# Graph attention with residual and layer norm: paired loads of x, a VectorE finish for two graphs, and new orders and banks

## The edit

The first part loads two graphs' `x` in one transfer into two double tiles, where four single tiles had one transfer each. The second part gives graphs 14 and 15 their last step on VectorE, as (y - mean) * inverse deviation in one pass; GpSimd then makes no shift for them and ScalarE does not normalise them. The third part writes new orders for all five engines and new tables of banks. The work of TensorE is the same. The long orders are cut here to their beginning and end.

```diff
 QK_BANK = ((0, 1, 2, 3, 0, 1),
-           (3, 0, 1, 3, 0, 1),
-           (3, 0, 1, 3, 0, 1),
-           (2, 3, 0, 2, 3, 0),
-           (1, 0, 1, 0, 2, 1))
-V_BANK = (2, 0, 1, 3, 0, 1, 3, 0, 3, 3, 0, 1, 3, 1, 3, 2)
-O_BANK = (2, 2, 2, 1, 2, 3, 0, 1, 0, 1, 2, 1, 3, 1, 0, 3)
-Y_BANK = (3, 3, 2, 3, 1, 2, 2, 0, 2, 0, 3, 0, 3, 2, 1, 2)
-PT_BANK = ((3, 1, 2, 3), (1, 0, 2, 1))
+           (2, 3, 0, 1, 2, 1),
+           (2, 1, 3, 2, 1, 3),
+           (0, 3, 2, 1, 3, 2),
+           (1, 2, 2, 3, 1, 2))
+V_BANK = (3, 0, 3, 2, 3, 1, 0, 2, 0, 2, 0, 3, 1, 2, 3, 2)
+O_BANK = (0, 0, 1, 1, 3, 1, 0, 1, 0, 1, 0, 1, 3, 1, 0, 3)
+Y_BANK = (2, 3, 2, 3, 1, 3, 2, 3, 2, 3, 0, 2, 0, 2, 2, 1)
+PT_BANK = ((0, 3, 1, 3), (1, 0, 3, 1))
...
-            def load_x(t):
-                if t >= RING:
-                    sp.wait_ge(y_done, t - RING + 1)
-                sp.dma_start(x_sb[t % RING][:, :], x[t, :, :]).then_inc(x_loaded[t % RING], 16)
+            def load_x(pair):
+                if pair >= 2:
+                    sp.wait_ge(y_done, 2 * (pair - 1))
+                sp.dma_start(x_sb[pair % 2][:, :, :], x[2 * pair:2 * pair + 2, :, :].rearrange("g p c -> p g c"))\
+                    .then_inc(x_loaded[pair % 2], 16)
...
             def store(t):
-                sp.wait_ge(out_done, t + 1)
+                if t < LAST_TURNED:
+                    sp.wait_ge(out_done, t + 1)
+                else:
+                    sp.wait_ge(last_out_done, t - LAST_TURNED + 1)
...
-            load_weights(7); load_adj(1)
-            for k in range(0, 4):
-                load_x(k)
-            load_xT(2, 0); load_xT(2, 1); move_graph(0); move_graph(1); load_adj(2); move(1); load_xT(3, 0)
...
+            load_weights(7); load_adj(1); load_x(0); load_x(1); load_xT(2, 0); load_xT(2, 1); move_graph(0)
+            move_graph(1); move(1); load_adj(2); load_xT(3, 0); load_xT(3, 1); move(2); load_x(2); store(0)
...
         @block.tensor
             for r in range(0, 6):
                 project_qk(0, r)
-            bias_v(0, 0); scores(0)
-            for r in range(0, 3):
+            project_qk(1, 0); scores(0)
+            for r in range(1, 5):
                 project_qk(1, r)
-            scores(1)
-            for r in range(3, 6):
-                project_qk(1, r)
-            project_qk(2, 0); scores(2)
+            scores(1); bias_v(0, 0); bias_v(1, 1); project_qk(1, 5); project_v(0); project_qk(2, 0); scores(2)
...
             for r in range(0, 3):
-                transpose_probs(15, r)
-            for k in range(12, 15):
-                attend(k)
-            bias_o(13, 0); bias_o(12, 1); project_out(12); transpose_probs(15, 3); project_out(13); attend(15)
-            bias_o(14, 0); bias_o(15, 1); project_out(14); project_out(15)
+                transpose_probs(14, r)
+            bias_o(11, 0); bias_o(10, 1); project_out(10); transpose_probs(14, 3); project_out(11)
+            transpose_probs(15, 0); transpose_probs(15, 1); attend(12); attend(13); bias_o(12, 0); bias_o(13, 1)
+            project_out(12); project_out(13); transpose_probs(15, 2); transpose_probs(15, 3); attend(14)
+            attend(15); bias_o(15, 0); bias_o(14, 1); project_out(14); project_out(15)
...
         @block.scalar
-            keep_qk(0, 0); keep_qk(0, 1); keep_w_hi(5); keep_bias_hi()
-            for r in range(2, 5):
+            keep_qk(0, 0); keep_qk(0, 1); keep_w_hi(5); keep_qk(0, 2); keep_xT_hi(0, 1)
+            for r in range(3, 6):
                 keep_qk(0, r)
-            keep_xT_hi(0, 1); keep_qk(0, 5); exp_row(0, 0); exp_row(0, 1)
-            for r in range(0, 3):
-                keep_qk(1, r)
-            keep_xT_hi(1, 0); keep_w_hi(6); keep_xT_hi(1, 1)
+            keep_bias_hi(); keep_qk(1, 0); exp_row(0, 0); keep_w_hi(6); keep_xT_hi(1, 0)
+            for r in range(1, 4):
+                keep_qk(1, r)
+            keep_xT_hi(1, 1); keep_qk(1, 4)
...
-            keep_pT(15, 0); keep_pT(15, 1); normalise(8); keep_oT_hi(12); keep_pT(15, 2); keep_oT_hi(13)
-            normalise(9); normalise(10); keep_oT_hi(14); keep_pT(15, 3); normalise(11); keep_oT_hi(15)
-            for k in range(12, 16):
-                normalise(k)
+            keep_pT(15, 1); keep_oT_hi(12); keep_oT_hi(13); normalise(9); normalise(10); keep_pT(15, 2)
+            keep_pT(15, 3); normalise(11); keep_oT_hi(14); keep_oT_hi(15); normalise(12); normalise(13)
...
         @block.vector
             def residual(t):
                 dve.wait_ge(y_psum, t + 1)
-                dve.wait_ge(x_loaded[t % RING], 16 * (t // RING + 1))
+                dve.wait_ge(x_loaded[t // 2 % 2], 16 * (t // 4 + 1))
...
+            def finish(t):
+                b = t % RING
+                dve.wait_ge(inv_std_done, t + 1)
+                nc.vector.tensor_scalar(y_sb[b][:, :], y_sb[b][:, :], mean_var[b][:, 0:1], inv_std[b][:, 0:1],
+                                        ALU.subtract, ALU.mult).then_inc(last_out_done, 1)
+
-            keep_w_lo(0); first_lo(0); keep_w_lo(1); keep_w_lo(2); tell_rows()
-            for k in range(3, 6):
+            keep_w_lo(0); first_lo(0)
+            for k in range(1, 5):
                 keep_w_lo(k)
-            keep_bias_lo(); first_lo(1)
+            tell_rows(); keep_w_lo(5); first_lo(1)
             for r in range(0, 4):
                 bias_row(0, r)
+            keep_bias_lo(); keep_w_lo(6)
...
+            residual(14); statistics(14); mean_and_var(14); residual(15); statistics(15); mean_and_var(15)
+            finish(14); finish(15)
...
         @block.gpsimd
             def scale_and_shift(t):
...
+                if t >= LAST_TURNED:
+                    return
                 pool.wait_ge(inv_std_done, t + 1)
...
```

More of the change, by code:

```diff
@@ L74, in sem @@
             return ctx.enter_context(nc.semaphore(name))
-        x_sb = [sb(f"x_sb{p}", [P, HIDDEN]) for p in range(RING)]
+        x_sb = [sb(f"x_sb{p}", [P, 2, HIDDEN]) for p in range(2)]
         adj_sb = [sb(f"adj_sb{p}", [P, QUAD, N]) for p in range(2)]
@@ L126, in attention_kernel @@
         xT_loaded = [sem(f"xT_loaded{h}") for h in range(HALVES)]
-        x_loaded = [sem(f"x_loaded{p}") for p in range(RING)]
+        x_loaded = [sem(f"x_loaded{p}") for p in range(2)]
         adj_loaded = [sem(f"adj_loaded{p}") for p in range(2)]
@@ L259, in _ @@
             load_xT(0, 1); load_adj(0); load_biases(); load_weights(6); load_xT(1, 0); load_xT(1, 1)
-            load_weights(7); load_adj(1)
-            for k in range(0, 4):
-                load_x(k)
-            load_xT(2, 0); load_xT(2, 1); move_graph(0); move_graph(1); load_adj(2); move(1); load_xT(3, 0)
[L264 to L267, removed]
+            load_weights(7); load_adj(1); load_x(0); load_x(1); load_xT(2, 0); load_xT(2, 1); move_graph(0)
+            move_graph(1); move(1); load_adj(2); load_xT(3, 0); load_xT(3, 1); move(2); load_x(2); store(0)
+            move(3); store(1); load_x(3); load_adj(3); move(4); load_x(4); store(3); store(2); move(5); store(5)
+            store(4); store(6); load_x(5); move(6); store(7); load_x(6)
+            for k in range(8, 11):
+                store(k)
+            load_x(7); store(11); store(13); store(12); store(14); store(15)
             for b in range(RING):
@@ L404, in _ @@
[L404 to L409, removed]
+            scores(3); project_qk(2, 4); project_qk(2, 5); project_v(1); bias_v(3, 0); bias_v(5, 1)
+            bias_v(2, 2); scores(4); project_v(2); project_v(3); attend(0); bias_v(4, 0); bias_o(0, 1)
@@ L410, in _ @@
+            scores(5); project_v(4); project_out(0); project_v(5); scores(6); project_qk(3, 0); project_qk(3, 1)
+            attend(1); scores(7)
+            for r in range(2, 6):
                 project_qk(3, r)
-            attend(1); bias_o(1, 0); bias_v(7, 1); scores(8); project_v(5); project_out(1); attend(2); attend(3)
-            bias_v(6, 0); scores(9); project_v(6); project_v(7); bias_o(2, 0); bias_o(3, 1); scores(10)
-            project_out(2); project_out(3); project_qk(4, 0); project_qk(4, 1); attend(4); attend(5); scores(11)
+            attend(2); bias_o(1, 0); bias_v(6, 1); bias_v(7, 2); scores(8); project_v(6); project_out(1)
@@ L414, in _ @@
+            project_v(7); attend(3); scores(9); bias_o(3, 0); bias_v(8, 1); bias_o(2, 2); project_out(2)
+            project_out(3); scores(10); project_qk(4, 0); project_qk(4, 1); attend(4); attend(5); scores(11)
             for r in range(2, 6):
                 project_qk(4, r)
-            attend(6); bias_v(8, 0); bias_o(5, 1); bias_o(4, 2); scores(12); project_out(4); project_out(5)
-            project_v(8); attend(7); scores(13); bias_o(6, 0); bias_v(9, 1); bias_v(10, 2); project_out(6)
@@ L418, in _ @@
[L418 to L422, removed]
@@ L423, in _ @@
-            transpose_probs(14, 3)
-            for r in range(0, 3):
-                transpose_probs(15, r)
-            for k in range(12, 15):
-                attend(k)
```

(129 more changed lines are left out.)

71 lines of the change are left out of this document (17 added, 54 removed).

## What the kernel has to compute

```python
q = (x @ Wq.T).reshape(B, N, 12, 32)
k = (x @ Wk.T).reshape(B, N, 12, 32)
v = (x @ Wv.T + bv).reshape(B, N, 12, 32)
a = einsum('bnhd,bmhd->bhnm', q, k) * 384 ** -0.5 + adj[:, None, :, :]
a = where(all(a == 0, axis=-1)[..., None], -inf, a)
a = nan_to_num(softmax(a, axis=-1))
o = einsum('bhnm,bmhd->bnhd', a, v).reshape(B, N, 384)
y = x + o @ Wo.T + bo
out = (y - mean(y)) / sqrt(var(y) + 1e-5)
```

## Where the time went without the edit

| what | value |
|---|---|
| time, median of 3 | 158.19 us (157.5 to 158.91) |
| the profiled execution: its own time | 157.74 us |
| the profiled execution: span of the slowest core | 155.8 us |
| TensorE busy | 144.7 us (93%) |
| ScalarE busy | 126.8 us (81%) |
| VectorE busy | 124.7 us (80%) |
| GpSimd busy | 109.8 us (70%) |
| ScalarE busy from 40 to 60 us | 20.00 us of 20 |
| TensorE's granted clock from 12 to 20 us | 0.87 |
| TensorE's granted clock from 40 to 148 us | 1.00 |

### One profiled run, no edit

One profiled execution on the slowest core, in us unless ns is written; L12 is line 12 of the kernel. 1 busy time (PEld: TensorE's weight loads), 2 busy tenths in 40 slices (PEclk: granted clock), 3 DMA queues, 4 the chain that ended last, 5 costly groups with the idle time before them and its releaser, 6 DMA issues.

```text
span 155.8 us, 4711 instructions; the slowest of 8 cores (154.1 to 155.8 us)
## 1 busy us (share of the span) xinstructions
PE 144.7 (93%) x1393; PEld 125.0 (80%) x1393; DVE 124.7 (80%) x575; ACT 126.8 (81%) x488; POOL 109.8 (70%) x129
## 2 busy tenths in 40 slices
PE   7596799999999999999999999999999999999950
PEld 6395799777898977779899788797988897988840
DVE  0345819798798899999999988999999997954870
ACT  4346578999999998999799999898986995967531
POOL 4000139998999999988789995979379956892231
PEclk9999779999999999999999999999999999999998
DMA  4884597502332246577567766666676686536522
GB/s 116 200 213 125 190 291 262 171 0 70 81 78 56 76 140 169 121 172 238 125 155 204 207 158 149 194 154 157 216 186 157 208 238 142 129 103 198 159 101 101
DMA packets 13672, 24.18 MB, mean 155 GB/s; under 512 B 2888, under 2 KB 8776, under 8 KB 13648
## 3 DMA queue, kind: packets, MB, share of 16 engines
q1 hardware_dynamic: 13648, 23.89, 56.3%
HBM read 9.72 MB, written 3.15 MB: 83 GB/s over the span
## 4 chain that ended last, share of the span: by engine, by line
PE 54%; DVE 12%; DMA 9%; ACT 8%; SPq 8%; issue 6%; DVEq 1%; POOL 0%; POOLq 0%; ACTq 0%
PE turn_bank L284 7%; PE turn_bank L292 6%; PE turn_bank L288 6%; SPq L240 6%; PE score_bank L335 5%; ACT probs L471 5%; PE turn_bank L319 4%; PE turn_bank L369 4%; PE turn_bank L380 4%; PE turn_bank L320 4%; PE turn_bank L323 4%; PE turn_bank L384 3%; PE turn_bank L381 3%; DMA staging<-wqk_dram 3%; DMA pT<-biases_dram 3%
## 5 line engine op out<-in xcount | busy, mean ns | idle before, releaser
L471 ACT ACTIVATE probs<-neg_a,fold 128x128 f32<-128x128 f32 x192 | 74.5, 399 | 2.4 <-DVE fold L591 2.4
L770 POOL TENSOR_TENSOR probs<-probs,row_scale 128x768 f32<-128x768 f32 x31 | 45.2, 1469 | 5.9 <-DVE row_scale L613 4.0
L591 DVE CUSTOM_DVE_ANT_0 neg_a<-score_bank,adj_sb 128x128 f32<-128x128 f32 x192 | 43.2, 284 | 4.8 <-PE score_bank L335 4.2
L749 POOL TENSOR_TENSOR fold<-neg_a 128x384 f32<-128x384 f32 x32 | 32.0, 1010 | 19.8 <-DVE fold L591 19.7
L471 ACT ACTIVATION_READ_ACCUMULATOR probs<-neg_a,fold 128x1 f32 x192 | 38.1, 199 | 0.0
L645 DVE STREAM_TRANSPOSE staging<-probs 128x768 f32<-128x768 f32 x28 | 26.8, 967 | 1.8 <-POOL probs L770 1.6
L284 PE MATMUL turn_bank<-xT_hi,w_hi 128*128 128x512 f32 (+1 forms) x90 | 23.1, 367 | 1.8 <-ACT xT_hi L438 1.6
L292 PE MATMUL turn_bank<-xT_lo,w_hi 128*128 128x512 f32 (+1 forms) x90 | 22.5, 360 | 0.0
L288 PE MATMUL turn_bank<-xT_hi,w_lo 128*128 128x512 f32 (+1 forms) x90 | 22.4, 359 | 0.0
L284 PEld LDWEIGHTS turn_bank<-xT_hi,w_hi 128*128 128x128 f32 x90 | 15.3, 197 | 5.0 <-issue 2.0
L292 PEld LDWEIGHTS turn_bank<-xT_lo,w_hi 128*128 128x128 f32 x90 | 15.9, 198 | 2.7 <-DVE xT_lo L556 0.2
(11 more groups left out here) (57 smaller groups left out, 243.1 us busy)
## 6 DMA issues: line engine op xcount, KB each, us to landing
pT<-staging SPq DMA_DIRECT2D x96, 96.0 KB, 2.2
xT_raw<-xT_dram SPq DMA_DIRECT2D x8, 384.0 KB, 4.9
x_sb<-x_dram SPq DMA_DIRECT2D x16, 192.0 KB, 3.3
out_dram<-y_sb SPq DMA_DIRECT2D x16, 192.0 KB, 2.2
pT<-staging SPq DMA_DIRECT2D x32, 48.0 KB, 1.9
staging<-wqk_dram SPq DMA_DIRECT2D x6, 192.0 KB, 4.8
adj_sb<-adj_dram SPq DMA_DIRECT2D x4, 256.0 KB, 4.7
staging<-wv_dram SPq DMA_DIRECT2D x1, 576.0 KB, 4.5
```

What stands on the lines that cost most here:

```text
L471: last = nc.scalar.activation(probs[t % PROB_BUFS][:, u, :], neg_a[t % NEG_BUFS][:, u, :], ACT.Exp, bias=fold[t % NEG_BUFS][:, u, N // 2:N ...
L591: last = nc.vector.tensor_tensor_reduce(out=neg_a[t % NEG_BUFS][:, u, :], in0=score_bank[:, r, c * N:(c + 1) * N], in1=adj_sb[q % 2][:, b, ...
L749: nc.gpsimd.tensor_tensor(fold[t % NEG_BUFS][:, u, 0:N // 2], neg_a[t % NEG_BUFS][:, u, 0:N // 2], neg_a[t % NEG_BUFS][:, u, N // 2:N], AL ...
L770: nc.gpsimd.tensor_tensor(probs[t % PROB_BUFS][:, u, :], probs[t % PROB_BUFS][:, u, :], row_scale[t % 2][:, u].unsqueeze(2).broadcast_to([ ...
```

## A guess before measuring

TensorE was taken to set the time, busy 144.7 of 155.8 us. Gains of 2.2 + 1.5 + 0.5 = 4.2 us, less 0.8 us, gave 158.2 - 3.4 = 154.8 us, range 152.3 to 158.4 us.

## Measured

Change in run time: -0.62%.

The kernel after took 157.76 us in the median against 158.33 us for the kernel before on the same chip. Some executions of either kernel run slower, a few by 8 to 10% with two cores at a granted clock near 0.82, and every ratio here leaves them out. The ratio of the two kernels is 0.9938, with a 95% interval of 0.9908 to 0.9967: 0.6% faster, about 1.0 us, where 3.4 us were forecast. A second comparison of the unchanged kernel after, in the last experiments, gave 0.9996 (0.9957 to 1.0035), so the change is worth between nothing and 0.9%.

A forecast was written before the change was run, and what follows sets the result against it.

The forecast's parts named there:

- the paired loads of x are off the path: Loading x two graphs at a time was claimed not to affect the time; no gain or cost was counted.
- The pause at the start: Before the first scores, TensorE's 2.16 us wait behind the bias rows and 1.5 us of lost clock should both go.
- The last step on VectorE: At the end, one VectorE pass of 0.56 us replaces GpSimd's shift and ScalarE's 0.71 us pass: 0.5 us saved.
- The 0.8 us taken off: Deducted from the 4.2 us gain in case other engines, ScalarE above all, can't keep pace with TensorE.
- ScalarE's full load from 40 to 60 us: ScalarE is busy for all of these 20 us and has little to give; the reason for deducting 0.8 us.
- The strongest way to the other side: New orders starve TensorE in the dense middle: two pauses with clock, 3.7 us each, 161.4 us; slower by over 1%: 0.12.

The follow-up runs named there:

- The start alone: Kernel before, only the start changed: bias rows converted after group 0, first v bias behind the q projection of group 2; 154.86 us, ratio 0.9835.
- the new kernel with adj mended: Kernel after, adj transfer for graphs 12 to 15 issued before the moves of graphs 6 and 7 (0.9832), or behind them but before store and x load (0.9866).

## Review

### Why the prediction was wrong

The forecast was 154.8 us (152.3 to 158.4), a gain of 3.4 us; the gain was 1.0 us. The direction was right in that comparison, though a second one of the same kernel showed no gain (ratio 0.9996), and 157.76 us lies inside the range; but the size was off by a factor of over three.

**The step that failed** was the sentence that the paired loads of x are off the path. They are, for their own data; what stands behind them in SyncE's new order was not looked at, and its cost was put at nothing. The paired load of 384 KB for graphs 6 and 7 and the store ahead of it stand right before the adj transfer (256 KB) of graphs 12 to 15 in SyncE's order. That transfer was issued at 79.5 to 82.1 us before and at 94.5 to 95.8 us after, took 4.0 to 7.1 us to land, and on five cores came after VectorE wanted it. On the slowest core VectorE then stood idle for 2.75 us, TensorE paused for 0.77, 0.41 and 1.05 us and ran at 1.2 GHz for a while behind that (granted clock 0.83 over 4 us, then 0.87 over 8 us): 4.0 us in one stretch. This is the main cause of the measured outcome. With the adj transfer issued ahead of that store and that load and nothing else changed, the ratio to the kernel before was 0.9866, and 0.9996 for the kernel after on the same chip, and the slowest core ended at 153.7 instead of 155.4 us in the mean; with it ahead of the moves as well, the ratio was 0.9832. On a base of 158.33 these two would be 156.2 and 155.7 us, 1.4 and 0.9 us from the forecast. The Trainium skill says in "DMA: Bandwidth & Descriptors", section "Queues, rings and completion order", that each DMA engine consumes the descriptors of one queue in ring order; the trace agrees, as the same transfer landed in 2.9 to 4.3 us ahead of the store and the load and in 4.6 to 7.1 us behind them. Which of the two delays it more isn't shown. Late issue alone does no harm: in the kernel before, moved behind a load and a store of 192 KB each and issued at 92.8 to 97.5 us, the transfer landed in 3.2 to 5.5 us and the ratio was 1.002.

**The pause at the start** (2.2 us and 1.5 us for the clock behind it) was seen rightly: converting the bias rows later takes both away, if the first v bias also comes late enough (right behind the scores of graph 1 it met the rows unmade, and the kernel before gained nothing, ratio 0.9989). The start alone, put into the kernel before, gave 1.9 us in the mean of the cores and 2.7 us on the slowest, where 3.7 us had been put. Two reasons can be seen. The clock was read on core 0, but two of the eight cores kept a granted clock of 1.00 behind the same pause. And a new wait of 0.5 us for the scores' bank came in that run. They don't account for all of the 1.8 us missing in the mean. In the kernel after, 1.0 us more comes back on six cores as the wait for the low part of the v weights, because GpSimd's subtraction had started ahead of VectorE's instruction for it, which took 2.98 us instead of 1.74. Moving the v projection one piece later only exchanged that wait for one of up to 1.3 us.

**The last step on VectorE** (0.5 us forecast) measured 0.43 us: 2.87 us instead of 3.30 us from the last residual to the end. The pass took 0.48 us where 0.56 us had been put, and GpSimd's power 0.71 us where it had taken 0.55 us. Put alone into the kernel before it gave a ratio of 0.9934 (0.9891 to 0.9977), which is too wide to size it.

**The 0.8 us taken off** for engines that can't keep pace was right in its sign and wrong in its place. ScalarE's full load from 40 to 60 us cost nothing that could be seen: the scores of graphs 3 and 12 lie about 64.6 us apart on core 0 both before and after, though the two orders don't do quite the same work in between.

**The strongest way to the other side** was pauses in the dense middle that bring the clock down, from ScalarE. One such stretch did come, on the slowest core, and cost 4.0 us, near the 3.7 us it had been priced at. It came from a DMA transfer, at 106 us.

A part stays open. The start alone took 1.9 us off the mean of the old kernel's cores, while the new kernel with adj mended was 1.3 and 1.7 us below the old one in its two runs, although it has the better finish too. The 1.0 us for the v weights would cover that; it was not taken away without a new wait, so it isn't shown.

### What to carry to other kernels

When the orders of a kernel change, follow every load up to its first consumer, not only those that the change names: compare the issue time, the landing time and the time of need of each. A transfer that lands with 1 us or less to spare on one core, as here on three of the eight, is late on another, and the slowest core sets the time, so read the spans of all cores before reading the slowest one. In one queue put the transfer that is needed first ahead of the large ones that can wait.

### What the runs showed that was not expected

- The landing time of one and the same transfer, a 256 KB adj tile, varies from core to core in one execution by 3.1 us (4.0 to 7.1 us), behind a 192 KB store and a 384 KB load; with it ahead of them the range is 1.4 us (2.9 to 4.3 us).
- Equal pauses don't cost equal clock. With the first v bias still too early, after 0.48 and 1.25 us of standing still, four cores fell to 1.2 GHz and the other four of the same execution did not. After pauses of 0.77, 0.41 and 1.05 us one core fell; after 0.49, 0.41 and 1.05 us in another execution of the same kernel one did not. After a single pause of 1.0 us, seen on six cores at about 23 us, none did.
- A VectorE instruction over 128 x 1152 with two SBUF inputs took 1.34 or 1.35 us when it started 0.1 to 0.6 us ahead of GpSimd's subtraction, 1.74 us when a subtraction that was running ended 0.5 us into it, and 2.98 us when the subtraction had started 0.2 to 0.8 us ahead of it. So 0.3 us in the order of two starts was worth 1.6 us.
